# Feed-forward stage of a two-layer kernel: rounding steps moved behind tiles 2 and 3, division by halves, x one group further ahead, later weights turned in the second group

### Which function is being tuned?

```python
def fp4_quant_dequant(x):            # blocks of 16 along the last dim
    scale = jnp.maximum(jnp.max(jnp.abs(xb), axis=-1, keepdims=True) / 6.0, 1e-12)
    xn = xb / scale
    idx = jnp.searchsorted(_MID, jnp.abs(xn))
    return (_GRID[idx] * jnp.sign(xn) * scale).reshape(shape)

def fp4_linear(x, w):
    return einsum('bsk,nk->bsn', fp4_quant_dequant(x), fp4_quant_dequant(w))

gate = fp4_linear(x, w_gate)         # 128 -> 352
y = fp4_linear(x, w_up)              # 128 -> 352
h = silu(gate) * y
x = x + fp4_linear(h, w_down)        # 352 -> 128; x was layer-normalised first
```

### What does the change do?

- `block_factors`: the two operations of a tensor and two constants become `scalar_tensor_tensor` with a broadcast column as the second tensor (`least_scale`, `ones`).
- `round_divide`: the hidden group is divided in two halves; the binade of a half waits for its own half.
- ScalarE: hidden half 0 behind the gate of tile 1, half 1 behind that of tile 2, x of group i+3 (was i+2, behind tile 1) behind that of tile 3; x of group 2 ahead of the loop.
- VectorE: levels of x behind product 0, levels of hidden half 0 behind product 1, maxima and factors of x group i+3 and the levels of hidden half 1 behind product 2. Group 2's x maxima and factors, four small copies and a memset go ahead of the loop. Statistics of the first eight tiles for the next stage go ahead of the last group's levels.
- GpSimd: two divisions of half a group, multiply back of x, of hidden half 0, division of x i+3, multiply back of half 1.
- `later_weights` runs at the head of step 1 and uses banks `DOWN` and `HT`; its readers move to step 1.
- In steps 8 and 9 the hidden tiles are transposed one tile ahead, in turn into `HT` and a bank of the up product; the root for the next stage goes ahead of the last `summed_down`.

```diff
             dve.wait_ge(w.step.sem, w.step.at(base + 1))
-            v.tensor_scalar(w.factor(g, 1), am, -SMALL / 6.0, -SMALL * 1e-12, ALU.mult, ALU.min).then_inc(w.step.sem, w.step.unit)
+            n = TPB * w.nb
+            v.scalar_tensor_tensor(w.factor(g, 1), am, -SMALL / 6.0, least_scale[:, 0:1].to_broadcast([P, n]), ALU.mult, ALU.min).then_inc(w.step.sem, w.step.unit)
...
-            v.tensor_scalar(w.factor(g, 0), iv, -(1.0 - 2.0 ** -23), None, ALU.mult).then_inc(w.step.sem, w.step.unit)
+            v.scalar_tensor_tensor(w.factor(g, 0), iv, -(1.0 - 2.0 ** -23), ones[:, 0:1].to_broadcast([P, n]), ALU.mult, ALU.mult).then_inc(w.step.sem, w.step.unit)
...
-            pool.tensor_tensor(out=w.by_blocks(w.value(g)), in0=w.blocks(g), in1=w.by_factor(g, 0), op=ALU.mult).then_inc(w.divided.sem, w.divided.unit)
+            pool.tensor_tensor(out=w.by_blocks(w.value(g), c0, c1), in0=w.blocks(g)[:, c0:c1], in1=w.by_factor(g, 0, c0, c1), op=ALU.mult).then_inc(w.divided.sem, w.divided.unit)
 
         def round_binade(act, w, g, hf):
-            act.wait_ge(w.divided.sem, w.divided.at(g + 1))
+            act.wait_ge(w.divided.sem, w.divided.at(w.parts * g + hf + 1))
+            if w is XR4 and g >= 2:
+                act.wait_ge(xqT_ready.sem, xqT_ready.at(g - 1))
+            if w is HR4 and not g:
+                act.wait_ge(affine_ready.sem, affine_ready.at(1))
...
+        def h_bank(g, j):
+            return UP4[0] if g >= NB - 2 and j % 2 else HT
...
+            round_divide(pool, XR4, 2)
             for i in range(NB + 1):
                 if i:
-                    round_divide(pool, HR4, i - 1)
+                    round_divide(pool, HR4, i - 1, 0)
+                    round_divide(pool, HR4, i - 1, 1)
                 if i + 2 < NB:
-                    round_divide(pool, XR4, i + 2)
+                    x_back(pool, i + 2)
                 if i:
                     h_back(pool, i - 1, 0)
+                if i + 3 < NB:
+                    round_divide(pool, XR4, i + 3)
+                if i:
                     h_back(pool, i - 1, 1)
-                if i + 2 < NB:
-                    x_back(pool, i + 2)
...
             codes_turned(0)
+            round_binade(act, XR4, 2, 0)
...
-                    if j == 2 and 1 <= i <= NB:
-                        round_binade(act, HR4, i - 1, 1)
                     if j == 3 and i + 1 < NB:
                         codes_turned(i + 1)
                     if i < NB:
                         gated_linear(i, j)
-                    if j == 0 and 1 <= i <= NB:
-                        round_binade(act, HR4, i - 1, 0)
-                    if j == 1 and i + 2 < NB:
-                        round_binade(act, XR4, i + 2, 0)
-                    if i == NB + 1 and j == 0:
+                    if j in (1, 2) and 1 <= i <= NB:
+                        round_binade(act, HR4, i - 1, j - 1)
+                    if j == 3 and i + 3 < NB:
+                        round_binade(act, XR4, i + 3, 0)
+                    if i == 1 and j == 0:
                         act.wait_ge(wpT_mm.sem, wpT_mm.at(1))
...
-                pe.wait_ge(hqT_ready.sem, hqT_ready.at(n))
+                early = g >= NB - 2
+                if early:
+                    pe.wait_ge(h_ready.sem, h_ready.at(NT))
+                pe.wait_ge(hqT_ready.sem, hqT_ready.at(n - 1 if early else n))
...
-                if i == NB + 1:
-                    pe.wait_ge(h_ready.sem, h_ready.at(NT))
+                if i == 1:
                     later_weights()
+                if i == 2:
+                    pe.wait_ge(router_made.sem, router_made.at(2))
                 for j in range(TPB):
-                    if i >= 2:
+                    if 2 <= i < NB or i >= NB and j == 0:
                         h_transposes(i - 2, j)
+                    if i >= NB and j < TPB - 1:
+                        h_transposes(i - 2, j + 1)
...
+            block_maxima(dve, XR4, 2)
+            block_factors(dve, XR4, 2)
+            for j, v in enumerate((k_scale, k_bias, q_scale, q_bias)):
+                nc.vector.tensor_copy(tiled4[:, j, :].rearrange("p (h d) -> p h d", d=HD), v[:].unsqueeze(1).to_broadcast([P, H, HD])).then_inc(wide_made.sem, wide_made.unit)
+            nc.vector.memset(b_qkv[:, 3 * D:], 0.0).then_inc(router_made.sem, router_made.unit)
             for i in range(NB):
                 make_h(i, 0)
                 if i + 2 < NB:
-                    block_maxima(dve, XR4, i + 2)
-                    block_factors(dve, XR4, i + 2)
+                    levelled(XR4, i + 2, 0)
                 make_h(i, 1)
                 if i:
                     levelled(HR4, i - 1, 0)
...
-                if i + 2 < NB:
-                    levelled(XR4, i + 2, 0)
...
                 make_h(i, 2)
+                if i + 3 < NB:
+                    block_maxima(dve, XR4, i + 3)
+                    block_factors(dve, XR4, i + 3)
                 if i:
                     levelled(HR4, i - 1, 1)
                 make_h(i, 3)
                 block_maxima(dve, HR4, i)
                 block_factors(dve, HR4, i)
...
+            dve.wait_ge(x2_ready.sem, x2_ready.at(2))
+            layernorm_stats(X, n0, n0 + 2 * TPB)
             levelled(HR4, NB - 1, 0)
             levelled(HR4, NB - 1, 1)
```

More of the change, by code:

```diff
@@ L232, in build @@
         x_small = sb("x_small", P, 8, L // 16)
+        least_scale = sb("least_scale", P, 1)
         wguT = sb("wguT", P, 2, FP)
@@ L728, in block_factors, with round_divide @@
             dve.wait_ge(w.step.sem, w.step.at(base + 3))
-            v.tensor_scalar(w.factor(g, 0), iv, -(1.0 - 2.0 ** -23), None, ALU.mult).then_inc(w.step.sem, w.step.unit)
-        def round_divide(pool, w, g):
+            v.scalar_tensor_tensor(w.factor(g, 0), iv, -(1.0 - 2.0 ** -23), ones[:, 0:1].to_broadcast([P, n]), ALU.mult, ALU.mult).then_inc(w.step.sem, w.step.unit)
+        def round_divide(pool, w, g, hf=0):
+            c = TPB // w.parts
+            c0, c1 = c * hf, c * hf + c
             pool.wait_ge(w.step.sem, w.step.at(w.base + 4 * (g + 1)))
@@ L1333, in _ @@
                         gated_linear(i, j)
-                    if j == 0 and 1 <= i <= NB:
-                        round_binade(act, HR4, i - 1, 0)
-                    if j == 1 and i + 2 < NB:
-                        round_binade(act, XR4, i + 2, 0)
-                    if i == NB + 1 and j == 0:
+                    if j in (1, 2) and 1 <= i <= NB:
[3 more added lines that the diff above has]
+                    if i == 1 and j == 0:
                         act.wait_ge(wpT_mm.sem, wpT_mm.at(1))
-                        nc.scalar.activation(WpT[:], bank[XT][:], ACT.Copy).then_inc(wpT_ready.sem, wpT_ready.unit)
+                        nc.scalar.activation(WpT[:], bank[DOWN][:], ACT.Copy).then_inc(wpT_ready.sem, wpT_ready.unit)
                         act.wait_ge(affine_mm.sem, affine_mm.at(1))
                         nc.scalar.activation(affine[:].unsqueeze(2), bank[7][:].rearrange("p (a b) -> p a b", a=4)[:, :, 0:1], ACT.Copy).then_inc(affine_ready.sem, affine_ready.unit)
+                    if i == NB + 1 and j == 0:
                         nc.scalar.activation(std[:, 0:1], ones[:, 0:1], ACT.Sqrt)
@@ L1345, in _ @@
                     normalised2(b)
+                if i == NB + 1:
+                    lot_root(act, LN3_FIRST)
                 if i >= 2:
                     summed_down(i - 2)
-            lot_root(act, LN3_FIRST)
             def normalised5(g):
@@ L1637, in later_weights @@
             def later_weights():
-                pe.wait_ge(xqT_ready.sem, xqT_ready.at(NB))
                 for c in range(HC):
-                    m = nc.tensor.transpose(bank[XT][:, c * P:(c + 1) * P], Wp_[:, c, :], ident[:])
+                    m = nc.tensor.transpose(bank[DOWN][:, c * P:(c + 1) * P], Wp_[:, c, :], ident[:])
                 m.then_inc(wpT_mm.sem, wpT_mm.unit)
-                nc.tensor.matmul(bank[GATE4][:, 0:NE], ones[:], w_rt[:], start=True, stop=True).then_inc(router_sums.sem, router_sums.unit)
-                pe.wait_ge(h_level.sem, h_level.at(4 * NB))
+                nc.tensor.matmul(bank[HT][:, 0:NE], ones[:], w_rt[:], start=True, stop=True).then_inc(router_sums.sem, router_sums.unit)
                 pe.wait_ge(wide_made.sem, wide_made.at(4))
@@ L2129, in _ @@
                     lot_rstd(dve, LN_LAST)
-                if i + 2 < NB:
-                    levelled(XR4, i + 2, 0)
+                if i == 1:
+                    dve.wait_ge(router_sums.sem, router_sums.at(1))
+                    nc.vector.scalar_tensor_tensor(w_router, bank[HT][:, 0:NE], -1.0 / D, w_rt[:], ALU.mult, ALU.add).then_inc(router_made.sem, router_made.unit)
                 make_h(i, 2)
+                if i + 3 < NB:
+                    block_maxima(dve, XR4, i + 3)
+                    block_factors(dve, XR4, i + 3)
                 if i:
@@ L2137, in _ @@
                 block_factors(dve, HR4, i)
```

(10 more changed lines are left out.)

5 lines of the change are left out of this document (3 added, 2 removed).

### What does the profiler show before the change?

How to read it: one execution, slowest core, us unless ns; L and a number is a source line. 1 busy time by engine, 2 the same in 40 slices (tenths; PEclk the granted TensorE clock), 3 DMA queues, 4 the chain that set the end, 5 groups by cost and what they waited for, 6 DMA issues and landing times.

```text
span 1222.1 us, 16513 instructions
## 1 busy us (share of the span) xinstructions
PE 1012.8 (83%) x5262; PEld 658.2 (54%) x5262; DVE 820.9 (67%) x1906; ACT 491.1 (40%) x976; POOL 451.7 (37%) x402
## 2 busy tenths in 40 slices
PE   3679863478857689999999999999999972999982
PEld 1356553256654445555557555555576651677762
DVE  7679997888556967777776777777767882342310
ACT  3889965545335632222223222222233320554440
POOL 6768883445413350000000000000003774577776
PEclk9789986689878899999999999999999995999996
DMA  2587771000000410000350010000001234556532
GB/s 81 170 273 229 231 247 30 0 1 1 1 1 18 163 70 17 18 26 17 146 228 16 10 26 18 17 17 17 1 19 42 94 127 120 122 100 126 98 29 21
DMA packets 66451, 91.30 MB, mean 75 GB/s; under 512 B 10191, under 2 KB 44337, under 8 KB 65873
## 3 DMA queue, kind: packets, MB, share of 16 engines
q1 hardware_dynamic: 52593, 81.77, 21.5%
q0 software_dynamic: 13504, 8.62, 4.8%
q10 hardware_dynamic: 288, 0.10, 0.0%
HBM read 46.51 MB, written 44.80 MB: 75 GB/s over the span
## 4 chain that ended last, share of the span: by engine, by line
PE 50%; POOL 5%; DMA 3%; issue 2%; DVE 1%; ACT 1%; POOLq 0%; SPq 0%; DVEq 0%; ACTq 0%
PE banks L1713 47%; POOL out_dram L1164 3%; DMA out_dram<-arena 2%; PE banks L1748 2%; POOL expert_in_scratch L1137 2%; PE banks L1768 1%; ACT arena L1489 1%; DMA arena<-expert_in_scratch 0%; ACT arena L1438 0%; DVE arena L2452 0%; PE banks L1923 0%; DMA expert_in_scratch<-arena,put_at 0%; DVE arena L2197 0%; ACT arena L1499 0%; POOLq L54 0%
## 5 line engine op out<-in xcount | busy, mean ns | idle before, releaser
L1713 PE MATMUL banks<-arena 128*128 128x128 f32 (+3 forms) x1480 | 383.4, 396 | 6.4 <-ACT arena L1499 5.9
L1713 PEld LDWEIGHTS banks<-arena 128*128 128x128 f32 (+1 forms) x1480 | 202.3, 191 | 80.5 <-issue 62.7
L1164 POOL DMA_INDIRECT out_dram<-arena x80 | 125.9, 1574 | 64.1 <-ACT arena L1489 35.2
L1422 ACT ACTIVATE arena<-banks 128x512 f32<-128x512 f32 x64 | 38.2, 597 | 173.5 <-PE banks L1748 173.5
L1133 POOL IOTA arena<- 128x32 f32 x1 | 0.2, 216 | 251.8 <-DVE ttt_proj_wT L2272 251.8
L1713 PEld LDWEIGHTS banks<-ttt_proj_w,arena 128*128 128x128 f32 x512 | 66.9, 191 | 31.3 <-issue 28.7
L2211 DVE TENSOR_TENSOR arena<-arena,banks 128x512 f32<-128x512 f32 x64 | 44.0, 688 | 50.1 <-PE banks L1713 50.0
L1544 PE MATMUL banks<-arena 128*32 128x64 f32 (+1 forms) x1024 | 63.4, 227 | 17.1 <-DVE arena L2028 17.0
L1131 POOL TENSOR_TENSOR router_x<-router_x,router_b 128x256 f32<-128x256 f32 x1 | 0.7, 729 | 202.0 <-ACT router_b L1447 202.0
L1544 PEld LDWEIGHTS banks<-arena 128*32 128x32 f32 x1024 | 60.8, 116 | 25.5 <-DVE arena L2028 22.0
L1137 POOL DMA_INDIRECT expert_in_scratch<-arena,put_at x64 | 62.7, 980 | 23.3 <-issue 18.0
(11 more groups left out here) (349 smaller groups left out, 2138.1 us busy)
## 6 DMA issues: line engine op xcount, KB each, us to landing
band_scratch<-arena SPq DMA_DIRECT2D x32, 512.0 KB, 3.8
arena<-band_scratch SPq DMA_DIRECT2D x128, 128.0 KB, 3.0
arena<-expert_in_scratch SPq DMA_DIRECT2D x14, 589.5 KB
expert_in_scratch<-arena SPq DMA_DIRECT2D x4, 1244.5 KB
expert_in_scratch<-arena SPq DMA_DIRECT2D x5, 982.5 KB
arena<-kT_scratch SPq DMA_DIRECT2D x16, 256.0 KB, 2.6
arena<-k_scratch SPq DMA_DIRECT2D x16, 256.0 KB, 2.7
arena<-in_L_ffn_W_dram SPq DMA_DIRECT2D x16, 256.0 KB, 3.2
```

Source lines behind the costliest of these rows:

```text
L1164: pool.indirect_dma_start(out=out_rows_dram, out_offset=bass.IndirectOffsetOnAxis(ap=y_at[0:r, s, j:j + 1], axis=0), in_=yo[0:r, q, j % 4, ...
L1422: nc.scalar.activation(hT[:, q, :], bank[2][:], ACT.Copy).then_inc(tt["hT"].sem, tt["hT"].unit)
L1713: return nc.tensor.matmul(out_, lhsT, rhs, start=start, stop=stop)
```

### How fast was the old version?

| | us |
|---|---|
| median of 3 runs | 1231.21 (1220.26 to 1231.99) |
| the profiled execution | 1223.89 |
| its span, first to last instruction | 1222.1 |
| TensorE busy in the span | 1012.8 (83%) |
| VectorE | 820.9 (67%) |
| ScalarE | 491.1 (40%) |
| GpSimd | 451.7 (37%) |
| mean granted TensorE clock | 0.924 of full speed |

### What happened to the run time?

Change in run time: -2.7%.

The changed kernel takes 1195.76 us (median of four runs, 1192.56 to 1196.37) against 1231.6 us for the kernel before on the same chip: a ratio of 0.9726, interval 0.9676 to 0.9776. A second measurement of both, late in the study, gave 1198.52 against 1227.48 us, ratio 0.9762 (0.9738 to 0.9785). So the change is worth 29 to 36 us; the forecast was 26 us and 1201 us, with a range of 1188 to 1218.

A forecast was written before the change was run, and what follows sets the result against it. It took waits to bound the stage: ScalarE for GpSimd's division, TensorE behind ScalarE, VectorE behind GpSimd. Groups 20.2, start -2.7 and tail 8.8 gave 26.3 us saved: 1197.6 to 1204.9, middle 1201, range 1188 to 1218.

The forecast's parts named there:

- L743's wait: ScalarE's binade step in the feed-forward stage, waiting for GpSimd's division: from 34.8 us to under 22.
- The swap of the operations: VectorE's factor operations with two tensor inputs: still held by GpSimd, gain 0; 0.4 us a group if a broadcast escaped.
- The wait left in the new place: First x factor operation on VectorE, moved beside GpSimd's multiply of half 0: 0 to 0.4 us instead of 1.39.
- the groups: Groups 2 to 7: 11.3 us each for 2 to 4, 10.3 each after; 64.8 against 85.0, 20.2 us saved.
- the rival of the moved wait: ScalarE's waits merely move and TensorE partly falls to half clock: gain 14 to 17 us, about 1212 us; chance 0.17.
- half clock throughout: Rival: TensorE at half clock in six groups, 20.2 us a group, time near 1256 us; chance 0.04.
- the first product: Start of the stage: first product at 233.0 instead of 228.66, behind power, division, binade, table load and gate.
- the start of group 2: End of group 1: 256.5 against 253.8, after two half-clock tiles, eight normalisations and an 11.3 us group 1.
- lost at the start: Cost of fetching x a group further ahead at the start: 2.7 us, bounds 1 and 6.
- the tail: From last factors to next stage: 17 us instead of 25.80; 8.8 saved, between 6 and 12.
- The chain of halves: Head of the tail: half division, binades, levels and multiply behind the last factors, 8.3 us.
- four tiles and the last copies: End of the tail: transposes and down matmuls 4.8 to 9.7 us, copies about 1.5; 8.6 with low clock at the head.

The follow-up runs named there:

- a: Changed kernel with hidden half 0's binade step back behind the gate of tile 0 and half 1's ahead of gate 2; 1212.81 us, ratio 0.9865 to the kernel before.
- b: Changed kernel with the hidden group divided in one operation, both binade steps waiting for it, places as changed; 1206.0 us, ratio 0.9809.
- d: Kernel before with the new scalar_tensor_tensor factor operations and nothing else; 1227.19 us, ratio 0.9992.
- c: Changed kernel with the two factor operations as tensor_scalar again (tensor and constants); 1198.24 us, ratio 0.9732.
- f: Changed kernel with x group 2's binade behind the first gate and the eight normalisations spread behind gates of tiles 1 and 2; 1190.91 us, again 1189.66 us.
- h: Changed kernel with the maxima and factors of x group i+3 right behind tile 0's product, during GpSimd's division; 1197.34 us, ratio 0.974.
- e: Changed kernel with the binade of x group 2 behind the first gate instead of ahead of the loop; 1193.81 us, ratio 0.9727.

### Why was the prediction right, and where it was off?

**Right: the mechanism.** Blocks of an in-order ScalarE behind GpSimd's long division bound the groups. a and b put them back one at a time and cost 16.0 and 9.1 us. L743's wait was to fall below 22 us and is 19.1. The swap of the operations was to gain nothing alone, and in d it gained nothing; what it left open for a broadcast second input, 0 to 0.4 us, came out at nothing, since new and old form take 0.38 and 0.37 us in the new place and 1.58 and 1.57 in the old. The wait left in the new place, 0 to 0.4 us in the forecast, is 0.19: 0.38 us at 260.28, ending at 260.66 just behind GpSimd's multiply (260.62), where the undisturbed operation takes 0.19. The larger form costs the 0.1 us a group that was forecast (c).

**Right: the groups.** Groups 2 to 4 took 34.7 us (289.68 less 254.96) and were to take 33.9; groups 5 to 7 took 30.7 and were to take 30.9. VectorE binds them as the sum has it: in c, some 0.1 us less on VectorE is some 0.1 us less a group. The clock is 1.00 from group 2 on, so neither the rival of the moved wait nor that of half clock throughout came about.

**Right to the digit: the first product.** The stage came 2.71 us sooner, since the codes did (222.48 and 225.19). Shifted by that, the first product starts at 230.32 + 2.71 = 233.03, forecast 233.0. The start of the kernel after, on GpSimd, VectorE and ScalarE:

```profile
223.91 2.93 POOL L1094 TENSOR_TENSOR std<-ve,minus_half 128x16 f32<-128x16 f32 x1 [1.19 <-DVE ve L580]
226.83 1.05 POOL L739 TENSOR_TENSOR arena<-XN,x_small 128x512 f32<-128x512 f32 x1
...
225.18 0.22 DVE L2143 COPY arena<-k_scale 128x128 f32<-128x128 f32 x1
225.58 0.22 DVE L2143 COPY arena<-q_bias 128x128 f32<-128x128 f32 x1
...
227.91 0.60 ACT L751 ACTIVATE banks<-arena 128x512 f32<-128x512 bf16 x1 [4.83 <-POOL arena L739]
228.53 1.28 ACT L1327 ACT_TABLE_LOAD   x1
...
230.32 0.52 DVE L2124 TENSOR_TENSOR arena<-arena,banks 128x352 f32<-128x352 f32 x1 [4.50 <-ACT arena L1327]
```

Power, division, binade, table and gate follow one another as summed. The four copies did not wait for GpSimd, as the prediction allowed; they ran in 0.22 us each during the power operation. That changes no time, since VectorE then waits 4.50 us.

**Off by 1.2 us: the start of group 2.** It was to begin at 256.5; shifted it begins at 257.7. Group 1 takes 12.25 us instead of 11.3. TensorE's second gate of that group waits 3.55 us until ScalarE, behind the eight normalisations, has taken the first. It then runs at half clock (granted clock 0.50, the lower level, from 242.7 to 246.0), and VectorE's second product waits 0.99 us for the up product:

```profile
239.16 3.17 ACT L1294 ACTIVATE XN<-X,shift,rstd 128x128 f32<-128x128 f32 x8
...
242.73 1.54 PE L1629 MATMUL banks<-wguT,arena 128*128 128x352 f32 x2 [3.55 <-ACT arena L1327]
...
245.56 0.52 DVE L2124 TENSOR_TENSOR arena<-arena,banks 128x352 f32<-128x352 f32 x1 [0.99 <-PE banks L1631]
```

The term "lost at the start", 2.7 us, was therefore 3.9. The prediction had the eight normalisations in its sum, but took group 1 behind them as dense, at 11.3 us. In f, with the clock at 1.00 there, group 1 takes 11.4 us, and f shows that both losses of this start, the late table and the normalisations in one piece, can be had back (7.1 us).

**Mis-sized: the tail.** It takes 13.5 us (13.4 from the end of the last factor operation, 320.58) and was to take 17; the saving is 12.3 us and was 8.8, its upper bound 12. The chain of halves, multiply included, was sized right: 8.3 us in the forecast, and GpSimd's last multiply ends 8.3 us after the last factors (328.86 less 320.58). The term that failed is the one behind it, four tiles and the last copies, 8.6 us "with the clock low at the head of it". GpSimd, then TensorE, then the window from the end of the multiply:

```profile
327.47 1.39 POOL L779 TENSOR_TENSOR arena<-arena,q_small 128x704 f32<-128x704 f32 x1 [1.32 <-DVE arena L762]
...
323.30 0.94 PE L1651 MATMUL banks<-wdT,arena 128*128 128x128 f32 x6 [1.78 <-ACT arena L1334]
328.32 0.91 PE L1651 MATMUL banks<-wdT,arena 128*128 128x128 f32 x6 [0.51 <-ACT arena L1334]
330.13 0.94 PE L1651 MATMUL banks<-wdT,arena 128*128 128x128 f32 x6 [0.34 <-ACT arena L1334]
...
328.86:333.93 5.07, 4.19 (x36) 3.77 (x34) 3.90 (x22) 2.68 (x8) 0.00 (x0) 1.00 0.00 0
```

It took 5.1 us. The waits were 1.78 us at most, the granted clock stayed 1.00, and six down matmuls take 0.91 to 0.94 us, near the 0.83 of full clock and far from the 1.65 of half. And the last group's first tile went through its down matmuls (328.32) while the multiply of half 1 still ran. At full clock the prediction's own figures give 4.8 + 1.5 = 6.3 us for four tiles, and 5.1 for three. So the term was too large by 2.3 us for the low clock at its head and by 1.2 for one tile.

The 2.3 us are in part luck, for the clock of this tail is not settled by its code. c and h have the same tail, and there it fell. Their tails, and TensorE in c:

```profile
326.44:341.37 14.93, 11.13 (x70) 10.14 (x68) 10.46 (x41) 6.87 (x13) 5.50 (x4) 0.77 0.00 1
326.35:340.77 14.42, 10.14 (x69) 8.96 (x67) 10.47 (x42) 6.77 (x13) 5.50 (x4) 0.88 0.00 1
...
329.16 0.94 PE L1651 MATMUL banks<-wdT,arena 128*128 128x128 f32 x6 [1.70 <-ACT arena L1334]
331.86 1.65 PE L1651 MATMUL banks<-wdT,arena 128*128 128x128 f32 x6 [1.54 <-ACT arena L1334]
```

The low clock cost c 1.6 and h 1.1 us (14.9 and 14.4 against 13.4), so even with it the tail is well below 17. In a, e, both profiles of f and the second of the kernel after it stayed at 1.00, with tails of 13.3 to 13.4 us. The Trainium skill (TensorE: Matmul & The Clock Gate, section HAM oscillation) tells of bursts between waits at the low clock; that was named as the danger of the tail. In the profile of the result no row of the tail shows it, in c and h the rows do.

**Sum.** 27.9 us in the stage against 26.3: groups 19.5 (forecast 20.2), start -3.9 (-2.7), tail 12.3 (8.8). That it came so near owes something to errors of opposite sign. A pair of medians shows more (35.8 in the first measurement, 29.0 in the second). Some of that can lie in the other stages, whose code is the same: between the profiles of this study the codes come at 222.5 to 228.9 us, and what follows the stage takes 851.8 to 858.1. Some can lie in the stage, of which the kernel before has one profile only and d, which differs from it in the wording alone, has 142.9 us. Why these vary was not settled.

### What carries over to other kernels?

On an in-order engine, look at what stands behind the instruction that waits, and move the wait behind the work that others want next; then cut the operation waited for, so that its first part is there when the queue comes to it. A stall is worth its length only where nothing else holds that engine at the same time. A step that is fetched "further ahead" in the steady loop must also be placed in the ramp: here its first instance stood ahead of a table load and a gate and cost the stage the 3.6 us that e got back.

### What did the runs show of the hardware?

- VectorE operations that wait for GpSimd wait for the end of the instruction that runs, and get in between two. The same factor operation takes 1.58 us behind one 2.59 us division; with two halves of it 0.38 us, and the second one 0.92. Each ends 0.03 to 0.05 us after the GpSimd instruction it waited for.
- Not every GpSimd instruction holds VectorE. During the 2.93 us power operation over 128x16 (223.91 to 226.84) four copies ran in 0.22 us each. In the kernel before the same copies stood behind the last factors, and there one took 2.61 us, until the division was done. So it is the GpSimd instruction that makes the difference; why the power operation doesn't hold them was not tried. VectorE and GpSimd in the kernel before:

```profile
339.06 2.61 DVE L2139 COPY arena<-q_scale 128x128 f32<-128x128 f32 x1
...
338.95 2.63 POOL L735 TENSOR_TENSOR arena<-arena,q_small 128x1408 f32<-128x1408 f32 x1 [2.74 <-DVE q_small L729]
```

- The length of the last wait alone does not tell whether TensorE's granted clock falls. The tail of one code, with waits of 1.54 to 1.78 us before its down matmuls, kept 1.00 in the kernel after (0.94 us for six) and fell in c and h (1.65 us). In the kernel before, 2.34 us at 272.43 kept 1.00 (0.94 us) and 2.86 at 285.96 did not (1.65 us); in d waits of 2.77 us went either way (1.40 us at 304.11, 0.94 at 318.87).
